# A gated-linear-attention and FFN kernel on 8 cores: the weights' rounding steps and the state's fading change places in the first stage's slots

## The chip, the cores and the metric

The kernel runs on the 8 NeuronCores of one Trainium2 chip. Each core takes one of the 8 sequences and runs the same program; the cores exchange nothing. The metric is device time in microseconds (us) of the slowest core. Engines are named as in the profile: PE is TensorE, DVE is VectorE, ACT is ScalarE, POOL is GpSimd, SP is SyncE, which issues the DMAs.

## The reference, cut to what matters

The input is x of 8 x 1024 x 256 in f32. Four layers follow each other, each on a layer norm of x and added to x.

```
x = x + gated_linear_attention(layernorm(x))   # the first stage, where the change is
x = x + fp4_ffn(layernorm(x))                  # inner size 704
x = x + causal_attention_rope(layernorm(x))    # 16 heads of 16
x = x + fp4_ffn(layernorm(x))                  # the same weights again
```

In the first layer k = sigmoid(x wk), f = 1 - k is the decay of a state of 128 x 128 for each of 2 heads, S = S f + k v, o = q S, and q and k are turned by an angle that is pi times a running sum of signs of f - 1/2. The output is gated, normalised and projected. In the FFN the weights and the inputs are rounded to FP4 in blocks of 16 along the row:

```
scale = max(|block|) / 6;  xn = block / scale
q = nearest of {0, .5, 1, 1.5, 2, 3, 4, 6} to |xn|, times sign(xn), times scale
```

## The kernel before

The 1024 rows of a core are 8 tiles of 128. The first stage is gla_phase. Each engine has a function slot(t, p), and in_slots calls it for t from -2 to 9, so a slot is a piece of program order on every engine, and each engine runs its own list in order and waits on semaphores. Slot t works on several tiles at once: tile t + 1 is projected (z_ps, then gates, running sums, angles), tile t goes through levels 0 to 3 of a blockwise score computation, tile t - 1 through levels 4 to 6, tile t - 2 gets its outputs and state sums, and tile t - 3 is projected out.

A level i works like this. PE computes scores i (L1681, L1682, or L1674, L1675 for the levels 5 and 6) from qq, qs, kk, ks. DVE then makes the next qq and qs (query_level, L1098, L1099), and copies the scores under a mask into att (take_level, L1117; ACT does it for levels 5 and 6, take_direct, L1571). POOL makes the next kk and ks (key_level, L1341, L1342). PE's scores i + 1 wait for all of them. Other names: key_products (POOL, L1324) are products of decays, key_starts (POOL, L1333) makes ks of the next tile, which PE's diagonal (L1651) needs; query_starts (DVE, L1081 to L1091) makes qd, qq, qs of the next tile; gate_output (DVE, L1128 to L1133) takes the outputs of tile t - 2; state_sums (PE, L1722 to L1727) needs the faded state of ACT (fade_state, L1555); project_qk is PE L1739, x16.

Beside this the stage quantises the FFN weights, which lie as rows in memory lent by the attention (att_QT in the profile), in 7 pieces of 640 columns. Piece n is begun in slot n - 1 (the table PIECES). DVE takes the largest, the scales, the division (L1161 to L1186) and the power of two (L1195); ACT makes of it the rounding constant (weights_roundings, L1467 and L1469); POOL adds the constant (weights_shift, L1370) and subtracts it (weights_round, L1376); DVE multiplies by the scale (weights_rescale, L1201). PE turns the finished weights at the end of slot 7 and after (L1787), once all 7 rescalings are done.

What is long and not part of a tile's work are therefore five instructions of 128 x 640 elements a slot, and what sets when they run is only their place in the three slot functions. In the kernel before, ACT's constant of a piece comes at the end of the slot in which the piece began, POOL's addition is the last thing in that same slot, behind key_starts and ahead of the next slot's key_level 4; POOL's subtraction comes in the next slot behind inverse_deviation, and DVE's rescaling at that slot's end, ahead of query_starts. fade_state stands at the end of ACT's slot for tile t - 1.

## Time and profile before

| | |
|---|---|
| median of 3 runs (lowest, highest) | 565.23 us (564.31, 576.75) |
| the profiled execution | 564.29 us, its slowest core spans 562.5 us, the others 560.7 to 562.2 |
| PE busy | 475.4 us (85%) |
| DVE busy | 425.7 us (76%) |
| ACT busy | 257.9 us (46%) |
| POOL busy | 262.0 us (47%) |
| mean granted TensorE clock of the cores | 0.933 to 0.945 |

The first stage lasts about 181 us of the 562.5. A busy share over the whole span says little of it; it is read slot by slot. In the rows below the slots are told by the start of PE's scores 4 (L1681): slot 1 begins so at 38.86 us, slot 2 at 55.32, slot 3 at 73.20, slot 4 at 91.09, slot 5 at 108.96, slot 6 at 128.36 and slot 7 at 144.43. "[1.71 <-POOL ...]" behind an instruction is the time that its engine sat idle before it, and what ended the idle time.

### The profile page before, as it was taken

What the parts mean: (1) busy time and instruction counts of PE and PEld (TensorE: products, weight loads), DVE (VectorE), ACT (ScalarE), POOL (GpSimd) and SP (SyncE); (2) the same over time, 40 slices, a digit from 0 to 9 for tenths busy, and PEclk for the clock granted to TensorE, in tenths of its full rate; (3) what the DMA queues carried; (4) which work ended last, traced back from release to release, by engine and by line L of the source; (5) the groups of instructions that cost most, each with busy time, mean ns of one, the idle gap of its engine ahead of it and who ended that gap; (6) DMA issues with size and microseconds to landing.
All of it is one profiled execution on the core that took longest, in us unless ns stands there. A gap on an engine that the chain in (4) does not pass through costs nothing.

```text
span 562.5 us, 8995 instructions; the slowest of 8 cores (560.7 to 562.5 us)
## 1 busy us (share of the span) xinstructions
PE 475.4 (85%) x2994; PEld 313.6 (56%) x2994; DVE 425.7 (76%) x991; ACT 257.9 (46%) x592; POOL 262.0 (47%) x397
## 2 busy tenths in 40 slices
PE   3577788797976888999999599999999987879996
PEld 3466777787765555665656444444444324546664
DVE  0899999888757889977558978896778622898964
ACT  3644546654354212124688455566576783212111
POOL 3589898888743565775844003000000120566441
PEclk9877888888788989999899989999999998999998
DMA  8920000000001100000000000000000000000000
GB/s 231 260 48 1 1 2 1 2 1 1 1 0 39 38 0 2 0 1 0 1 0 2 2 2 2 2 2 1 1 2 2 2 1 1 0 11 9 19 10 28
DMA packets 8126, 10.27 MB, mean 18 GB/s; under 512 B 969, under 2 KB 7634, under 8 KB 8018
## 3 DMA queue, kind: packets, MB, share of 16 engines
q1 hardware_dynamic: 8082, 9.71, 6.6%
q8 instruction: 24, 0.39, 0.3%
q14 instruction: 20, 0.16, 0.1%
HBM read 8.60 MB, written 1.05 MB: 17 GB/s over the span
## 4 chain that ended last, share of the span: by engine, by line
PE 54%; DVE 25%; issue 9%; POOL 7%; ACT 4%; DMA 0%; DVEq 0%; POOLq 0%; ACTq 0%
PE att_OT_ps L2333 6%; PE att_ST L2316 5%; PE att_MX L2283 5%; PE ffn_shared_ps L770 5%; DVE att_maxes L2146 4%; PE ffn_up_ps L653 3%; PE gla_score_ps L1681 3%; PE gla_z_ps L1739 3%; PE ffn_gate_ps L653 2%; PE ffn_hT_ps L737 2%; DVE front_xn L218 2%; DVE ffn_hq L166 2%; PE ffn_gate_ps L671 2%; DVE ffn_hscale L87 2%; PE ffn_p_misc L681 1%
## 5 line engine op out<-in xcount | busy, mean ns | idle before, releaser
L2146 DVE TENSOR_REDUCE att_maxes<-att_MX 128x1 f32<-128x512 f32 (+3 forms) x176 | 87.0, 555 | 18.4 <-PE att_MX L2286 11.9
L2261 ACT ACTIVATE att_PT<-att_ST 128x512 f32<-128x512 f32 (+3 forms) x192 | 83.2, 493 | 38.2 <-PE att_ST L2319 27.1
L206 POOL TENSOR_SCALAR front_rstd<-front_mv 128x1 f32<-128x1 f32 x16 | 8.2, 512 | 144.9 <-DVE front_mv L200 144.8
L2316 PE MATMUL att_ST<-att_QT,att_KT 128*128 128x512 bf16 (+3 forms) x192 | 60.6, 328 | 2.8 <-ACT att_PT L2261 2.3
L2283 PE MATMUL att_MX<-att_KT,att_QT 128*128 128x512 bf16 (+3 forms) x176 | 56.2, 338 | 3.9 <-DVE att_maxes L2146 3.3
L770 PE MATMUL ffn_shared_ps<-wdT,ffn_hqT 128*128 128x256 f32 x192 | 50.1, 404 | 1.4 <-ACT ffn_hqT L610 0.9
L1681 PE MATMUL gla_score_ps<-gla_qq,gla_kk 128*128 128x64 f32 x160 | 31.5, 323 | 17.1 <-POOL gla_ks L1342 9.1
L653 PE MATMUL ffn_up_ps<-wuT,ffn_xqT 128*128 128x352 f32 x128 | 43.8, 466 | 0.0
L770 PEld LDWEIGHTS ffn_shared_ps<-wdT,ffn_hqT 128*128 128x128 f32 x192 | 34.8, 194 | 15.7 <-issue 6.8
L653 PE MATMUL ffn_gate_ps<-wgT,ffn_xqT 128*128 128x352 f32 x128 | 41.7, 469 | 1.1 <-ACT ffn_xqT L616 1.1
L593 ACT ACTIVATE ffn_silu<-ffn_gate_ps 128x704 f32<-128x704 f32 x16 | 12.1, 757 | 66.5 <-PE ffn_gate_ps L653 60.0
L135 POOL TENSOR_TENSOR ffn_h<-ffn_h,ffn_hmagic 128x704 f32<-128x704 f32 x15 | 25.1, 1674 | 37.4 <-DVE ffn_hmagic L128 37.4
L2333 PE MATMUL att_OT_ps<-att_PT,att_V 128*32 128x512 f32 (+3 forms) x384 | 41.0, 498 | 0.4 <-ACT att_PT L2261 0.4
L1681 PEld LDWEIGHTS gla_score_ps<-gla_qq,gla_kk 128*128 128x128 f32 x160 | 28.9, 229 | 21.1 <-DVE gla_att L1117 10.7
L1098 DVE TENSOR_TENSOR gla_qq<-gla_qq,gla_prod 128x128 f32<-128x128 f32 x56 | 25.6, 458 | 16.0 <-PE gla_score_ps L1682 8.5
L2316 PEld LDWEIGHTS att_ST<-att_QT,att_KT 128*128 128x128 bf16 x192 | 18.4, 97 | 31.1 <-ACT att_PT L2261 22.1
L1341 POOL TENSOR_TENSOR gla_kk<-gla_kk,gla_prod 128x128 f32<-128x128 f32 x55 | 27.2, 494 | 16.9 <-PE gla_score_ps L1682 11.4
L2283 PEld LDWEIGHTS att_MX<-att_KT,att_QT 128*128 128x128 bf16 x176 | 17.1, 98 | 28.5 <-DVE att_maxes L2146 20.8
L653 PEld LDWEIGHTS ffn_gate_ps<-wgT,ffn_xqT 128*128 128x128 f32 x128 | 23.3, 190 | 15.5 <-issue 2.7
L653 PEld LDWEIGHTS ffn_up_ps<-wuT,ffn_xqT 128*128 128x128 f32 x128 | 23.6, 195 | 10.4 <-issue 0.5
L2319 PE MATMUL att_ST<-att_w_mask_k,ident_b 128*128 128x128 bf16 x128 | 27.6, 219 | 0.0
L329 DVE TENSOR_TENSOR ffn_h<-ffn_up_ps,ffn_silu 128x704 f32<-128x704 f32 x16 | 14.3, 892 | 17.5 <-PE ffn_up_ps L653 12.2
(272 smaller groups left out, 1238.7 us busy)
## 6 DMA issues: line engine op xcount, KB each, us to landing
att_KT<-const_fills SPq DMA_DIRECT2D x1, 1024.0 KB, 13.2
att_QT<-const_fills SPq DMA_DIRECT2D x1, 1024.0 KB, 7.8
out<-x_all SPq DMA_DIRECT2D x8, 128.0 KB, 1.7
x_all<-x SPq DMA_DIRECT2D x1, 768.0 KB, 11.6
att_QT<-L_ffn_w_down SPq DMA_DIRECT2D x1, 704.0 KB, 12.3
att_QT<-L_ffn_w_gate SPq DMA_DIRECT2D x1, 640.0 KB, 6.1
att_QT<-L_ffn_w_up SPq DMA_DIRECT2D x1, 640.0 KB, 7.2
gla_mask<-const_level_masks SPq DMA_DIRECT2D x1, 448.0 KB, 11.3
```

The lines of the kernel that those rows point to most:

```text
L135: self.nc.gpsimd.tensor_tensor(q.data[:, p, :], q.data[:, p, :], q.magic[:, p, :], ALU.add).then_inc(self.done[q.name + "_shifted"], 1)
L653: last = nc.tensor.matmul(out[:, a, 0:HALF], xqT[:, p, k, :], wT[:, k, a * HALF:(a + 1) * HALF], start=k == 0, stop=k == KD - 1)
L770: last = nc.tensor.matmul(down_ps, hqT[0:rows, 1 - p, k, :], wdT[0:rows, k, :], start=k == 0, stop=k == HK - 1)
L1098: V.tensor_tensor(second, second, first, ALU.mult)
L1341: G.tensor_tensor(first, first, second, ALU.mult)
L1681: mm(out, kk[:, p, s], halves(qq[:, p, s], L)[:, :, 1, :], start=True, stop=False)
L2146: VE.tensor_reduce(maxes[:, ph, hh, i % HALF_TILES, half:half + 1], MX[:, u % UNIT_RING, 0:unit_keys(i, half)[0]], AX.X, ALU.max).then_inc ...
L2261: A(PT[:, m % 2, hh, cs:QHALF], ST[:, (GROUP * m + hh) % SCORE_RING, cs:QHALF], ACT.Exp, scale=SCALE_B).then_inc(done["exp"], 1)
L2283: last = mm(MX[:, u % UNIT_RING, 0:keys], QT[:, PHASES[ph][0], h, at:at + P], KT[:, h, k_first:k_first + keys], start=True, stop=not masked)
L2316: last = mm(ST[:, n % SCORE_RING, cs:QHALF], KT[:, h, kt * P:(kt + 1) * P], QT[:, qh, h, cs:QHALF], start=True, stop=not diag)
L2319: last = mm(ST[:, n % SCORE_RING, cs:cs + P], ident_b[:, :], w["mask_k"][:, :], start=False, stop=True)
L2333: last = mm(OT_ps[hh * 32:(hh + 1) * 32, cs:QHALF], V[:, kt, at:at + VCOLS], PT[:, m % 2, hh, cs:QHALF], start=kt == 0, stop=kt == HALF_TI ...
```

## The change

Four things move, and nothing is added or taken away. POOL's addition of a piece (weights_shift) comes up to a slot later: in the next slot, between key_level 6 and key_products 4. POOL's subtraction (weights_round) comes one slot later but near its head, right behind key_level 4. DVE's rescaling comes in that same later slot in the middle, behind gate_output and ahead of query_level 6. ACT makes the rounding constants in the next slot behind the angles, and fade_state stands between the gates and the angles of the slot in which its result is used.

```diff
@@ DVE, weights and slot @@
                 if stage == "rescale":
-                    for n in PIECES.get(t - 1, ()):
+                    for n in PIECES.get(t - 2, ()):
                         weights_rescale(n)
...
                 if last and t <= tiles:
                     gate_output(t - 2, p_last)
+                weights(t, "rescale")
                 next_front(t, 2, 3)
...
                     take_level(t, p, 2)
-                weights(t, "rescale")
@@ POOL, slot @@
                     key_level(t - 1, p_late, 4)
+                for n in PIECES.get(t - 2, ()):
+                    weights_round(n)
...
-                for n in PIECES.get(t - 1, ()):
-                    weights_round(n)
...
                     key_level(t - 1, p_late, 6)
+                for n in PIECES.get(t - 1, ()):
+                    weights_shift(n)
...
                     key_starts(t + 1, p_next)
-                for n in PIECES.get(t, ()):
-                    weights_shift(n)
@@ ACT, slot @@
                     gates(t + 1, p_next)
+                if last and t - 2 >= 1 and hands_on(t - 2):
+                    fade_state(t - 2, p_last)
+                if nxt:
                     angles(t + 1, p_next)
+                for n in PIECES.get(t - 1, ()):
+                    weights_roundings(n)
...
                     next_state(t - 2)
-                for n in PIECES.get(t, ()):
-                    weights_roundings(n)
-                if late and t - 1 >= 1 and hands_on(t - 1):
-                    fade_state(t - 1, p_late)
```

POOL's list around the border of two slots reads so before (L1333 is key_starts, L1370 the addition, the pair after it key_level 4, the products those of the next tile):

```order
L1324 TENSOR_TENSOR gla_prod<-gla_prod 128x2
L1333 TENSOR_TENSOR gla_ks<-gla_kk,gla_delta 128x256
L1370 TENSOR_TENSOR att_QT<-att_QT 128x640
L1341 TENSOR_TENSOR gla_kk<-gla_kk,gla_prod 128x16x8
L1342 TENSOR_TENSOR gla_ks<-gla_ks,gla_prod 128x16x8
L1324 TENSOR_TENSOR gla_prod<-gla_prod 128x128
```

and so after the change:

```order
L1324 TENSOR_TENSOR gla_prod<-gla_prod 128x2
L1333 TENSOR_TENSOR gla_ks<-gla_kk,gla_delta 128x256
L1341 TENSOR_TENSOR gla_kk<-gla_kk,gla_prod 128x16x8
L1342 TENSOR_TENSOR gla_ks<-gla_ks,gla_prod 128x16x8
L1376 TENSOR_TENSOR att_QT<-att_QT 128x640
L1324 TENSOR_TENSOR gla_prod<-gla_prod 128x128
```

The addition has left the place between key_starts and key_level 4, and the subtraction of another piece stands behind key_level 4. Further down in POOL's slot, from key_level 6 (the first pair) to key_level 2 (the last pair), the list after the change is:

```order
L1341 TENSOR_TENSOR gla_kk<-gla_kk,gla_prod 128x4x32
L1342 TENSOR_TENSOR gla_ks<-gla_ks,gla_prod 128x4x32
L1370 TENSOR_TENSOR att_QT<-att_QT 128x640
L1324 TENSOR_TENSOR gla_prod<-gla_prod 128x16
L1341 TENSOR_TENSOR gla_kk<-gla_kk,gla_prod 128x64x2
L1342 TENSOR_TENSOR gla_ks<-gla_ks,gla_prod 128x64x2
```

Before, the same rows stood there without L1370. On DVE the two pieces of the difference that repeat slot by slot are these (L1131 and L1133 end gate_output, L1098 and L1099 behind them are query_level 6; L1081 and L1085 are query_starts):

```order
 L1131 BN_STATS gla_ostats<-gla_o 128x6
 L1133 BN_AGGR gla_omv<-gla_ostats 128x2
+L1201 TENSOR_TENSOR att_QT<-att_QT 128x640
 L1098 TENSOR_TENSOR gla_qq<-gla_qq,gla_prod 128x4x32
 L1099 TENSOR_TENSOR gla_qs<-gla_qs,gla_prod 128x4x32
...
 L1099 TENSOR_TENSOR gla_qs<-gla_qs,gla_prod 128x32x4
 L1117 COPY_PREDICATED gla_att<-gla_mask,gla_score_ps 128x32x4
-L1201 TENSOR_TENSOR att_QT<-att_QT 128x640
 L1081 TENSOR_TENSOR gla_qd<-gla_q,gla_delta 128x256
 L1085 TENSOR_TENSOR gla_qq<-gla_q,gla_prod 128x256
```

The rescaling has moved from the slot's end to ahead of query_level 6. PE's list is the same in both kernels.

## Rows read from the trace of the kernel before

**Rows 1.** Busy time of each engine in the slots 1 to 6 (view by stretches).

```profile
core 5: us, PE busy (x) PEld busy (x) DVE busy (x) ACT busy (x) POOL busy (x), PEclk, DMA share, GB/s
...
38.80:55.30 16.50, 12.31 (x86) 10.88 (x87) 16.40 (x39) 5.98 (x17) 15.16 (x28) 0.79 0.00 0
55.30:73.20 17.90, 12.96 (x105) 11.55 (x105) 17.04 (x44) 11.41 (x34) 15.83 (x31) 0.90 0.00 1
73.20:91.10 17.90, 14.99 (x119) 13.54 (x119) 17.07 (x43) 9.93 (x29) 15.88 (x31) 0.90 0.00 1
91.10:109.00 17.90, 14.99 (x119) 13.73 (x119) 16.39 (x43) 10.54 (x31) 16.16 (x31) 0.90 0.01 2
109.00:128.40 19.40, 16.48 (x119) 14.96 (x119) 16.80 (x43) 10.51 (x30) 16.22 (x31) 0.83 0.00 1
128.40:144.40 16.00, 13.81 (x100) 12.07 (x100) 14.09 (x34) 7.43 (x23) 13.46 (x28) 0.84 0.00 1
```

**Rows 2.** Chain that ended last, end of slot 4: start us, us, what.

```profile
105.43 0.87 POOL gla_ks L1333
106.30 1.68 POOL att_QT L1370
...
108.40 0.43 POOL gla_ks L1342
```

**Rows 3.** Who waited for whom, PE, first stage: us in total, times, longest.

```profile
PE gla_score_ps L1681 <- POOL gla_ks L1342: 9.1, 6, 1.7
PE gla_score_ps L1681 <- DVE gla_att L1117: 6.7, 5, 2.3
...
PE gla_score_ps L1674 <- POOL gla_ks L1342: 4.1, 2, 2.1
```

**Rows 4.** PE in order of time: start us, us, instruction, idle before it.

```profile
48.10 0.69 PE L1681 MATMUL gla_score_ps<-gla_qq,gla_kk 128*128 128x64 f32 x2 [0.45 <-DVE gla_att L1117]
...
49.19 3.76 PE L1739 MATMUL gla_z_ps<-gla_xnT,gla_w_qk 128*128 128x128 f32 x16
...
85.28 2.03 PE L1739 MATMUL gla_z_ps<-gla_xnT,gla_w_qk 128*128 128x128 f32 x16
...
102.67 0.33 PE L1681 MATMUL gla_score_ps<-gla_qq,gla_kk 128*128 128x64 f32 x2
...
108.96 0.66 PE L1681 MATMUL gla_score_ps<-gla_qq,gla_kk 128*128 128x64 f32 x2 [1.71 <-POOL gla_ks L1342]
```

**Rows 5.** DVE in order of time, slots 1 and 4.

```profile
43.07 2.08 DVE L1186 TENSOR_TENSOR att_QT<-att_QT 128x640 f32<-128x640 f32 x1
...
47.62 0.43 DVE L1117 COPY_PREDICATED gla_att<-gla_mask,gla_score_ps 128x128 f32<-128x128 int32 x1
...
99.81 0.43 DVE L1117 COPY_PREDICATED gla_att<-gla_mask,gla_score_ps 128x128 f32<-128x128 int32 x1
...
104.19 0.85 DVE L1201 TENSOR_TENSOR att_QT<-att_QT 128x640 f32<-128x640 f32 x1
...
106.51 1.62 DVE L1098 TENSOR_TENSOR gla_qq<-gla_qq,gla_prod 128x128 f32<-128x128 f32 x1
```

**Rows 6.** POOL in order of time, slots 1, 5 and 6.

```profile
42.94 1.54 POOL L1376 TENSOR_TENSOR att_QT<-att_QT 128x640 f32<-128x640 f32 x1
...
122.78 0.53 POOL L1341 TENSOR_TENSOR gla_kk<-gla_kk,gla_prod 128x128 f32<-128x128 f32 x1 [1.11 <-PE gla_score_ps L1682]
...
134.23 0.51 POOL L1341 TENSOR_TENSOR gla_kk<-gla_kk,gla_prod 128x128 f32<-128x128 f32 x1 [1.19 <-PE gla_score_ps L1675]
```

**Rows 7.** ACT in order of time, slot 4.

```profile
94.82 0.42 ACT L1530 ACTIVATE gla_delta<-gla_turn 128x256 f32<-128x256 f32 x1 [2.25 <-DVE gla_turn L1057]
96.91 0.44 ACT L1571 ACTIVATE gla_att<-gla_score_ps 32x64 f32<-32x64 f32 x2 [1.68 <-PE gla_score_ps L1675]
...
104.32 0.83 ACT L1467 ACTIVATE att_QT<-att_QT,gla_minus_one 128x640 f32<-128x640 f32 x1
...
105.83 0.68 ACT L1555 ACTIVATE gla_faded<-gla_state,gla_prod 128x128 f32<-128x128 f32 x2
```

## The prediction, made before the changed kernel ran

> **What bounds the kernel now.** Only the first stage, about 181 us, is touched; what follows it has no instruction moved and should shift as a whole. I read the stretches first, to see which engine fills a slot. From one start of scores 4 to the next it takes 16.5, 17.9, 17.9, 17.9, 19.4 and 16.0 us, slots 1 to 6, and no engine is far from full: in slot 3 DVE is busy 17.07 of 17.90 us, POOL 15.88 and PE 14.99 [rows 1]. Then the chain of waits at a slot's border: POOL makes ks of the next tile (0.87), adds the constant to a weight piece (1.68), and only then makes ks of level 4, on which PE's scores 4 wait [rows 2]. PE sat idle 1.71 us there [rows 4]. The view of PE's waits has six waits on that release, 9.1 us, of which four are 1.71 (they open slots 3 to 6); 4.1 us more are scores 6 of slots 1 and 2, behind POOL's subtraction [rows 3]. DVE's masked copies are waited for five times, 6.7 us [rows 3]. So two of the three full engines are waited for, in turn.
>
> **A term that the busy shares hide.** DVE and POOL hold each other up. At 42.94 POOL's subtraction starts and takes 1.54, and DVE's division of 640 columns started at 43.07 takes 2.08 [rows 5, 6], against 0.85 for DVE's rescaling of the same size [rows 5]: it stood still for 1.2. At 106.51 DVE's L1098 takes 1.62 [rows 5] while POOL's addition runs from 106.30 [rows 2]. So an addition or subtraction on POOL costs DVE up to 1.5 wherever DVE is then at work on two SBUF operands. The Trainium skill says the same in GPSIMD Engine Reference, Key points: the two engines share SBUF interfaces, and POOL contends with VectorE instructions that read two SBUF inputs. That rule speaks against the change, since it makes the new place of the addition matter on DVE; the trace agrees, with 1.62 and 2.08.
>
> **Part by part.**
>
> *The addition leaves the slot's border.* Slots 3 to 6 each opened behind a 1.71 wait. Without the addition, key_level 4 follows key_starts and ks is ready 1.68 sooner; DVE's L1098 there is no longer held either. The slots that end there are 2 to 5. What is late next: PE's own list in front of scores 4, which ended 1.71 sooner, so all of the wait can go, but no more.
>
> *Its new place is in the middle of the slot.* It runs right behind key_level 6, some 7 us into the slot. DVE is then on its way to att of level 1, on which PE's scores 2 wait. Ahead of it DVE also gets the rescaling, 0.85 [rows 5]. So that path grows by up to 1.5 + 0.85 = 2.4, and what the path can bear is the gap between DVE's copy and PE's scores 2. In slot 4 the copy ended at 100.24 and scores 2 began at 102.67 [rows 4, 5]: 2.4 to spare. But DVE follows the earlier border by only part of the 1.7, since it was nearly full. I take 0.6 of 1.71 as given back: 1.1 gained in each of the slots 3 and 4. In slot 5 scores 2 came later (19.4 us slot), the gap is larger, and I take 1.6. Together 3.8. Bounds for these three: nothing, and 3 x 1.7 = 5.1.
>
> *Slot 1 has no such room.* There the copy ended at 48.05, and PE, idle for 0.45, began scores 2 at 48.10 [rows 4, 5]. Everything added to DVE's path shows. Removed from it: the 1.2 that the subtraction cost. Added: the rescaling 0.85, up to 1.5 for the addition, and about 0.8 since the subtraction now stands near the slot's head, where DVE's next query level and POOL's key_level 5 queue behind it. By its order alone that is +1.9, and POOL's small instructions between two long ones of DVE add some 0.5: +2.4. Bounds: 0 (the addition finds DVE waiting) and 1.5 + 0.85 + 0.8 = 3.2. Slot 2 has the same growth, but loses the 2.0 wait of scores 6 and the 1.71 at its end; I count both ways about equal: -0.1, between -1.7 and +1.6.
>
> *Slot 0* loses the subtraction and gets the addition, which now waits for ACT's constant made after the angles: +0.15, between -1 and +0.6.
>
> *Slots 6 and 7 get more work.* The last piece's addition moves from slot 5 to slot 6, and its subtraction from 6 to 7. In slot 6 POOL is idle 1.19 ahead of key_level 6 [rows 6], but the addition stands behind that wait and can't use it. 1.6 more of POOL's time comes ahead of key_level 3 and key_starts, less small idle times of 0.3: +1.3, between 0 and 1.6. Slot 7 has no next tile and much idle time on POOL: +0.2. PE turns the first weights only at the end of slot 7, where the last rescaling, now in the slot's middle, is done.
>
> *ACT's moves cost nothing.* The constants (from 104.32 to 105.83, 1.5 us) go behind the angles, where ACT was idle 1.68 until scores 5; the fading, twice 0.68, goes ahead of the angles, where it was idle 2.25 [rows 7]. Were that cover gone, they would delay xn, g and v by 1.5, and with them PE's project_gate, 1.5 a slot. The end of ACT's list in a slot gets 2.8 shorter, so the next gates may start sooner; they then wait for PE instead, and I count no gain.
>
> Sum without the clock: -3.8 + 2.4 - 0.1 + 0.15 + 1.3 + 0.2 = +0.15 us. In words: the border wins what the first two slots and slot 6 lose.
>
> *The clock.* In slots 3 to 5 the granted clock is 0.90, 0.90 and 0.83 of full [rows 1]: part of each slot runs at 1.2 GHz, the rest at 2.4. The price shows in project_qk, 3.76 us for 16 matmuls at 49.19 and 2.03 at 85.28 [rows 4]. With the 1.71 gaps gone PE is idle less ahead of these stretches, which may keep the clock up. If it does, at 0.90 of 17.9 us one slot has 3.6 us at the low level and PE could be 1.8 faster in it, but DVE and POOL, at 16 to 17 us of work, let only some 0.4 of it through. I take -1.2 for the three slots, between 0 and -3.
>
> Against the profiled execution, 564.29, this gives 564.29 + 0.15 - 1.2 = 563.2 us. The median of the runs shown is 565.23, 0.9 above it; if the runs after scatter as before, the median may be that much higher, which the range takes in.
>
> **Rivals.**
>
> *The border's gain comes whole.* For it: four waits of 1.71 and two of about 2 on PE, all behind exactly the two instructions that leave [rows 3], and 2.4 of room in slot 4. Against it: DVE's 17.07 busy of 17.90. If the addition mostly finds DVE on PSUM operands or waiting, 4 x 1.71 = 6.8 is gained, less 1.3 in slot 6 and about 0.2 each in 0, 1 and 7, plus 1.2 by the clock: 564.3 - 6.8 + 1.9 - 1.2 = 558.2.
>
> *DVE becomes the bound.* This is the one on the other side. In every slot DVE stands still behind the addition for 1.5 and has the rescaling ahead of the copy of level 1. For it: slot 1, with no room at all, and 17.04, 17.07 busy in slots 2 and 3. Against it: these busy times hold the standstills that go (1.3 at the border). It decides where DVE reaches the copy of level 1 more than 2.4 later in its slot than before. Then slots 3 to 5 gain nothing, slots 1 and 2 lose 2.4 and 1.6, slot 6 1.3, with slots 0 and 7 0.35: 564.3 + 5.6 = 569.9.
>
> *The change does what it says and POOL is as full as ever.* POOL's work of 16 us a slot stays; a slot of 17.9 can't fall under it. That is no rival in time for slots 2 to 4, where I gain 1.1 at most, and limits the first rival to 1.7 to 2.0 a slot.
>
> **How the numbers follow.** I give my forecast, gains and losses that nearly cancel, from 560.5 to 567, a chance of 0.58; the whole gain 0.20; DVE as the bound 0.20; anything else 0.02. The range from 558.5 to 569 cuts into each rival's tail, and leaves out no more than 2 in 10. Two per cent, about what a measurement of this kernel can tell from no change, is 11.3 us: faster means under 553.9, slower over 576.5. Every term at its good bound gives about -5.1 - 1.7 - 1 - 3 = -10.8 us, and at its bad bound +3.2 + 1.6 + 0.6 + 1.6 + 0.2 = +7.2. So faster 0.02, same 0.96, slower 0.02.
>
> **What would show it.** Right: no 1.71 waits on POOL's L1342 ahead of scores 4 in slots 3 to 6; slots 3 to 5 of 16.8, 16.8 and 17.8 us; slot 1 of some 19 us with a wait of PE on DVE's L1117 ahead of scores 2; slot 6 of 17.3; a DVE instruction of 1.5 or more beside each L1370. Wrong: slot 1 no longer than 16.5 (then the first rival), slots 3 and 4 still at 17.9 with PE waiting on DVE (then the second), or ACT waited for ahead of project_gate. A changed time behind the first stage would be none of these.

## The result, and the profile after

The changed kernel takes 562.02 us (median; lowest 560.44) beside 566.38 us for the kernel before. In some executions of either kernel the cores of one die run at a lower clock and take some per cent longer; the medians contain these executions, and the ratio leaves them out. It is 0.9952, with an interval of 0.9935 to 0.9969: 2.7 us gained, far inside 2 per cent. The profiled execution took 561.57 us, its slowest core spans 559.8.

The view by stretches of the kernel after, core 3, its slowest, in the same slots as in [rows 1]; the two stretches at 139.84 and 147.64 halve slot 7, and the last stretch is the rest up to the first matmul of the FFN:

```profile
38.99:56.28 17.29, 12.99 (x86) 11.28 (x87) 15.64 (x39) 6.03 (x17) 14.88 (x28) 0.70 0.00 0
56.28:73.93 17.65, 13.44 (x104) 12.40 (x105) 15.99 (x42) 8.69 (x25) 15.83 (x31) 0.81 0.00 1
73.93:90.70 16.77, 14.01 (x121) 12.16 (x119) 15.72 (x42) 11.07 (x34) 16.07 (x31) 1.00 0.01 1
90.70:107.25 16.55, 13.94 (x118) 12.15 (x119) 16.15 (x43) 10.59 (x32) 15.85 (x31) 1.00 0.00 1
107.25:123.83 16.58, 13.94 (x119) 12.16 (x119) 16.18 (x43) 10.61 (x32) 15.88 (x31) 1.00 0.01 2
123.83:139.84 16.01, 13.05 (x100) 11.61 (x101) 13.72 (x35) 9.76 (x30) 15.55 (x28) 0.89 0.00 1
139.84:147.64 7.80, 7.80 (x46) 7.10 (x45) 5.72 (x15) 1.21 (x5) 5.77 (x14) 0.50 0.01 2
147.64:155.54 7.90, 6.42 (x48) 5.75 (x48) 3.45 (x12) 2.58 (x9) 4.70 (x13) 0.85 0.00 0
155.54:179.51 23.97, 16.71 (x112) 13.09 (x110) 16.59 (x43) 10.66 (x30) 8.69 (x16) 0.88 0.01 2
```

Slots 3 to 5 were 17.9, 17.9 and 19.4 us at a granted clock of 0.90, 0.90 and 0.83; they are 16.77, 16.55 and 16.58 at 1.00. Slot 7 now begins at 139.84 and not at 144.43, 4.6 us earlier. But the first matmul of the FFN begins at 179.51 where it began at 181.56 before, so 2.5 us of the 4.6 are given back between them. What follows the first stage is as long as ever, 380.3 us against 380.9.

PE's waits of the kernel after, from 30 to 230 us:

```profile
PE gla_score_ps L1681 <- POOL gla_ks L1342: 6.7, 5, 2.6
PE gla_score_ps L1681 <- DVE gla_att L1117: 6.5, 5, 1.6
...
PE gla_bank L1764 <- ACT gla_o L1457: 4.4, 2, 3.5
PE gla_score_ps L1674 <- DVE gla_qs L1099: 2.9, 1, 2.9
PE gla_score_ps L1674 <- POOL gla_ks L1342: 1.9, 2, 1.6
```

The four waits of 1.71 that opened slots 3 to 6 [rows 3] are gone. Two longer waits ahead of scores are new: 2.9 us for DVE's L1099 ahead of scores 6 in slot 2, where PE waited 1.96 for POOL before, and 2.6 us for POOL. PE at the end of slot 6, and POOL's addition in the middle of it:

```profile
136.40 0.66 PE L1681 MATMUL gla_score_ps<-gla_qq,gla_kk 128*128 128x64 f32 x2 [2.61 <-POOL gla_ks L1342]
...
136.93 0.67 PE L1681 MATMUL gla_score_ps<-gla_qq,gla_kk 128*128 128x64 f32 x2
```

```profile
128.90 2.11 POOL L1370 TENSOR_TENSOR att_QT<-att_QT 128x640 f32<-128x640 f32 x1
```

Scores 3 of slot 6 wait 2.61 us for POOL, whose list is full with the last piece's addition there. Behind it each pair of scores takes 0.66 and not 0.41: PE runs at 1.2 GHz, and it stays so through the first half of slot 7 (0.50 above). The same half in the kernel before, on core 4 and on core 5, its slowest:

```profile
146.11:153.91 7.80, 7.57 (x72) 6.81 (x72) 5.74 (x19) 1.59 (x6) 5.96 (x16) 1.00 0.01 2
```

```profile
144.43:152.23 7.80, 7.80 (x53) 7.20 (x54) 5.46 (x16) 0.81 (x3) 4.81 (x13) 0.67 0.01 2
```

In 7.8 us PE got through 72 matmuls at full clock before, on seven of the eight cores, and through 53 on the slowest; after the change it gets through 46 at half clock on seven cores. That is where the gain went. From the start of slot 7 to the FFN the median of the cores took 34.9 us before and takes 39.6. The eighth core after the change, core 5, has the same wait of 2.61, but its clock is back at 0.99 in the first half of slot 7, and it takes 36.9. So the wait does not always cost the same.

Where PE waited 1.71 at the borders, POOL's two long operations now lie otherwise beside DVE's. POOL and DVE in slot 4 of the kernel after:

```profile
90.41 1.59 POOL L1376 TENSOR_TENSOR att_QT<-att_QT 128x640 f32<-128x640 f32 x1
97.38 1.53 POOL L1370 TENSOR_TENSOR att_QT<-att_QT 128x640 f32<-128x640 f32 x1
```

```profile
91.03 0.42 DVE L1044 SCALAR_TENSOR_TENSOR gla_q<-gla_z_ps,gla_sig 128x256 f32<-128x256 f32 x1 [0.23 <-ACT gla_sig L1488]
91.37 0.81 DVE L1161 TENSOR_REDUCE att_QT<-att_QT 128x40 f32<-128x640 f32 x1
95.75 0.85 DVE L1186 TENSOR_TENSOR att_QT<-att_QT 128x640 f32<-128x640 f32 x1
97.53 2.07 DVE L1201 TENSOR_TENSOR att_QT<-att_QT 128x640 f32<-128x640 f32 x1
```

At the slot's head the subtraction finds DVE on an operand in PSUM and on a reduction with one input, and holds up nothing. In the middle the addition finds the rescaling, which takes 2.07 and not its 0.85. So the two meet once in such a slot, and DVE stands still for 1.2; before, they met twice, at the border (DVE's L1098 takes 1.62) and at the division. There DVE paid in slots 1 and 3 (2.08 [rows 5] and 2.09), and POOL in slots 2, 4 and 5, where the division had begun first (2.2 to 2.3 for the subtraction).

### The profile page after: what moved, and what is told of

Read it like the earlier page. It is cut to its first block, busy times and chain, and to the rows that moved or that the text cites. A ratio compares the mean times of both kernels' runs of the same rounds, so it can differ in the third digit from the quotient of the medians.

```text
span 559.8 us, 8995 instructions; the slowest of 8 cores (556.0 to 559.8 us)
## 1 busy us (share of the span) xinstructions
PE 474.0 (85%) x2994; PEld 310.1 (55%) x2994; DVE 420.0 (75%) x991; ACT 257.0 (46%) x592; POOL 261.5 (47%) x397
## 4 chain that ended last, share of the span: by engine, by line
PE 50%; DVE 23%; POOL 15%; issue 7%; ACT 4%; DMA 0%; DVEq 0%; POOLq 0%; ACTq 0%
PE att_OT_ps L2333 6%; PE att_MX L2283 5%; PE att_ST L2316 5%; PE ffn_shared_ps L770 4%; DVE att_maxes L2146 4%; PE ffn_up_ps L653 3%; PE gla_z_ps L1739 3%; POOL gla_kk L1341 3%; POOL gla_ks L1342 3%; PE ffn_gate_ps L653 3%; POOL gla_prod L1324 2%; PE ffn_hT_ps L737 2%; POOL att_QT L1370 2%; DVE ffn_hq L166 2%; PE gla_score_ps L1681 2%
## 5 line engine op out<-in xcount | busy, mean ns | idle before, releaser
L2146 DVE TENSOR_REDUCE att_maxes<-att_MX 128x1 f32<-128x512 f32 (+3 forms) x176 | 87.1, 556 | 18.4 <-PE att_MX L2286 11.9
L770 PE MATMUL ffn_shared_ps<-wdT,ffn_hqT 128*128 128x256 f32 x192 | 48.4, 393 | 1.4 <-ACT ffn_hqT L610 0.9
L653 PE MATMUL ffn_up_ps<-wuT,ffn_xqT 128*128 128x352 f32 x128 | 45.2, 478 | 0.0
L653 PE MATMUL ffn_gate_ps<-wgT,ffn_xqT 128*128 128x352 f32 x128 | 43.4, 484 | 1.1 <-ACT ffn_xqT L616 1.1
L1681 PEld LDWEIGHTS gla_score_ps<-gla_qq,gla_kk 128*128 128x128 f32 x160 | 27.2, 219 | 21.5 <-DVE gla_att L1117 18.6
L1098 DVE TENSOR_TENSOR gla_qq<-gla_qq,gla_prod 128x128 f32<-128x128 f32 x56 | 22.3, 397 | 13.0 <-PE gla_score_ps L1682 7.6
```

The lines of the kernel that those rows point to most:

```text
L653: last = nc.tensor.matmul(out[:, a, 0:HALF], xqT[:, p, k, :], wT[:, k, a * HALF:(a + 1) * HALF], start=k == 0, stop=k == KD - 1)
L770: last = nc.tensor.matmul(down_ps, hqT[0:rows, 1 - p, k, :], wdT[0:rows, k, :], start=k == 0, stop=k == HK - 1)
L1098: V.tensor_tensor(second, second, first, ALU.mult)
L1681: mm(out, kk[:, p, s], halves(qq[:, p, s], L)[:, :, 1, :], start=True, stop=False)
L2146: VE.tensor_reduce(maxes[:, ph, hh, i % HALF_TILES, half:half + 1], MX[:, u % UNIT_RING, 0:unit_keys(i, half)[0]], AX.X, ALU.max).then_inc ...
```

## The experiments

### The whole change again, and each part alone

The changed kernel ran again beside three others. The first undoes all but one thing: of the kernel before, only POOL's addition is moved, to the place behind key_level 4.

```diff
 POOL, slot, against the kernel before
                 if late:
                     key_level(t - 1, p_late, 4)
+                for n in PIECES.get(t - 1, ()):
+                    weights_shift(n)
...
                     key_starts(t + 1, p_next)
-                for n in PIECES.get(t, ()):
-                    weights_shift(n)
```

> The changed kernel once more, unaltered, as the yardstick for the other runs of this chip. Both theories expect 0.995 of the kernel before, some 2.8 us less, with slots 3 to 5 at 16.8, 16.6 and 16.6 us and slot 7 (from its scores 4 to the first weight turns) at a low clock.

> The kernel before with one thing moved: POOL's addition of a piece stands directly behind the next slot's key_level 4 instead of ahead of it. Subtraction, rescaling, constants and fading stay where they were. Theory 1, the wait at the slot's border is what paid, and with the gap gone PE's clock stays up: the waits of PE on POOL's L1342 ahead of scores 4 in slots 3 to 6 fall from 1.71 us to under 0.3, slots 3 to 5 take 16.6 to 17.2 us, and the kernel gains 1 to 4 us on before, since slots 1 and 2 keep their 2 us waits ahead of scores 6. Rival, POOL is full with 16 us a slot and it needs the subtraction at the slot's head and ACT's shorter list too: slots 3 to 5 stay above 17.5 us and the time is within 0.5 us of before.

The changed kernel gave 561.79 us, ratio 0.9949 [0.9936, 0.9963]: the same. The addition alone gave 558.98 us, **0.9885 [0.9856, 0.9915]**, over twice the gain of the whole change, and more than the 4 us that were expected at most. Its stretches (core 7), slots 2 to 7:

```profile
53.52:70.00 16.48, 13.03 (x104) 11.67 (x105) 14.82 (x43) 9.75 (x28) 15.78 (x31) 0.90 0.00 1
70.00:86.75 16.75, 13.54 (x120) 12.17 (x119) 15.77 (x42) 10.34 (x31) 16.05 (x31) 1.00 0.00 1
86.75:103.44 16.69, 13.60 (x118) 12.15 (x119) 15.75 (x43) 10.39 (x32) 15.99 (x31) 1.00 0.01 2
103.44:120.14 16.70, 13.60 (x118) 12.16 (x119) 15.76 (x43) 10.39 (x32) 16.00 (x31) 1.00 0.01 1
120.14:135.93 15.79, 12.90 (x100) 11.70 (x101) 12.97 (x35) 8.71 (x28) 14.68 (x29) 0.87 0.00 1
135.93:151.63 15.70, 14.21 (x96) 12.85 (x95) 8.27 (x25) 4.53 (x16) 8.95 (x23) 0.69 0.00 1
```

Slots 3 to 5 are as short as in the changed kernel. Slot 2 is 1.2 shorter than in the changed kernel and slot 1, of 16.44, 0.85; in the median of the eight cores it is 0.8 and 0.3. In slots 3 to 5 the rest of the change brings 0.3 us more (49.9 us for the three against 50.1), so nearly all that they gain comes from taking the addition out of the border. Against the changed kernel the median core is also 0.6 shorter in slot 6 and 2.6 shorter from slot 7 to the FFN (37.0 and 39.6), though core 7 shown here has 39.6 too. That last difference is the largest, and it goes with the clock in slot 7, which is 0.97 on two cores and 0.68 to 0.87 on the others.

The next run puts DVE's rescaling back to the slot's end, with the rest as changed:

```diff
 DVE, slot, against the changed kernel
-                weights(t, "rescale")
                 next_front(t, 2, 3)
...
                     take_level(t, p, 2)
+                weights(t, "rescale")
```

> The changed kernel, but with DVE's rescaling back at the slot's end, ahead of query_starts (for the same piece as in the changed kernel). Theory 1, DVE's path to the copy of level 1 bounds slots 1 and 2, and the 0.85 us of the rescaling lie on it: slots 1 and 2 together 0.8 to 1.7 us shorter than in the changed kernel, slots 3 to 5 unchanged or 0.3 longer each, since there DVE's end of slot is what scores 4 wait for; in sum 0 to 1.5 us less than the changed kernel. Rival, POOL's list alone sets those slots: slots 1 and 2 unchanged within 0.2 us, slots 3 to 5 longer by up to 0.85 each, 1 to 2.5 us more than the changed kernel.

561.5 us, 0.9950 [0.9938, 0.9963], equal to the changed kernel. Slots 3 to 5 are the same to 0.01 (16.76, 16.56, 16.57), slots 1 and 2 are 0.3 shorter each, and slot 6 is 14.87 and not 16.01. In the steady slots 3 to 5 the rescaling's place is therefore free: in this run it is L1098 that stands still beside the addition (1.54), in the changed kernel it is the rescaling. What slots 1, 2 and 6 gain here is not lost again up to the FFN (39.3 us from slot 7 on, against 39.6); behind the first stage the median core takes 1.3 longer (381.5 against 380.2), and the slowest core begins slot 0 1.3 later than the slowest of the changed kernel. Why, the runs don't show.

Then ScalarE's part, with constants and fade as in the kernel before:

```diff
 ACT, slot, against the changed kernel
                     gates(t + 1, p_next)
-                if last and t - 2 >= 1 and hands_on(t - 2):
-                    fade_state(t - 2, p_last)
-                if nxt:
                     angles(t + 1, p_next)
-                for n in PIECES.get(t - 1, ()):
-                    weights_roundings(n)
...
                     next_state(t - 2)
+                for n in PIECES.get(t, ()):
+                    weights_roundings(n)
+                if late and t - 1 >= 1 and hands_on(t - 1):
+                    fade_state(t - 1, p_late)
```

> The changed kernel with ScalarE's part undone: the rounding constants stand at the end of the slot in which the piece began, and the fade at the end of ACT's slot for tile t - 1. Theory (the prediction's zero for ACT's moves): the time is that of the changed kernel, 562.0 within 0.7 us, and its slots 3 to 5 stay at 16.5 to 16.8 us. Rival (the shorter end of ACT's list helps the next tile's gates, or the constants now come late for POOL in the middle of the slot): more than 1 us apart from the changed kernel, longer if ACT's shorter list helped, shorter if POOL waited for the constants.

561.99 us, 0.9947 [0.9929, 0.9965]: ScalarE's moves neither cost nor bring time (slots 4 and 5 are 0.15 longer without them).

### Where the subtraction stands

Starting from the run with the late rescaling, the subtraction goes back behind inverse_deviation, some 3 us ahead of the addition:

```diff
 POOL, slot, against the run with the late rescaling
                     key_level(t - 1, p_late, 4)
-                for n in PIECES.get(t - 2, ()):
-                    weights_round(n)
...
                     inverse_deviation(t + 2, (p + 2) % DEEP)
+                for n in PIECES.get(t - 2, ()):
+                    weights_round(n)
```

> The run that had the changed kernel with the rescaling back at its slot's end, and in addition POOL's subtraction no longer at the slot's head behind key_level 4 but behind inverse_deviation, as in the kernel before, one slot later than there. Theory (a long POOL operation at the head delays key_level 5 and what queues behind it): slots 1 and 2, which took 16.8 and 17.2 us with the subtraction at the head, get 0.3 us or more shorter each, and the time is 560.0 to 561.2. Rival (the subtraction's place is free, and what cost slots 1 and 2 was the addition in mid-slot): 561.5 within 0.6 us. A second rival: scores 6 wait for POOL again in slots 1 and 2, and it is 1 us or more longer.

568.22 us, 1.0049 [1.0028, 1.0070]: slower than the kernel before, and some 6 us behind the run that it starts from. None of the expectations had this size. The second rival had the direction and its sign came, as PE waits 2.13 and 1.96 for POOL ahead of scores 6 in slots 1 and 2, but slot 1 is no longer than before this move; the 6 us are lost in slots 2 to 6, 0.9 to 1.6 in each. DVE and POOL in its slot 4:

```profile
96.84 2.08 DVE L1186 TENSOR_TENSOR att_QT<-att_QT 128x640 f32<-128x640 f32 x1
99.85 1.62 DVE L1098 TENSOR_TENSOR gla_qq<-gla_qq,gla_prod 128x128 f32<-128x128 f32 x1
```

```profile
96.70 1.54 POOL L1376 TENSOR_TENSOR att_QT<-att_QT 128x640 f32<-128x640 f32 x1
99.78 1.55 POOL L1370 TENSOR_TENSOR att_QT<-att_QT 128x640 f32<-128x640 f32 x1
```

DVE stands still twice within 5 us, and POOL spends 3 of these 5 on the weights ahead of key_level 2. Slots 2 to 5 take 18.2, 18.4, 17.7 and 18.0 us (core 7); the 18.4 had a granted clock of 0.98, so it is not the clock. How much of this is DVE's two standstills and how much is POOL's delay of its own keys is not told apart. The addition in the middle of the slot, the place that the change gives it, is only borne because the subtraction has left the middle. The two moves on POOL belong together; the addition alone could have gone to the head instead.

### What the two operations cost in all

```diff
 POOL, weights_shift and weights_round, against the changed kernel
-                G.tensor_tensor(ffn_rows[:, c], ffn_rows[:, c], magic, ALU.add)
+                c = slice(c.start, c.start + 16)
+                G.tensor_tensor(ffn_rows[:, c], ffn_rows[:, c], magic[:, 0:16], ALU.add)
 (the subtraction alike)
```

> The changed kernel with POOL's addition and subtraction of the rounding constant on 16 of the 640 columns of each piece (most of the rounding of the weights is left out): what the two operations cost in all, wherever they stand. Theory (POOL's list and what DVE loses beside it are what the steady slot of 16.6 us is made of): slots 3 to 5 fall under 15.5 us and the time by 6 us or more, to 556 or less. Rival (DVE's own list of 15.7 to 16.2 busy us holds the slot): slots 3 to 5 stay at 16.0 to 16.6, and the time falls by less than 4 us.

550.8 us, 0.9744 [0.9715, 0.9773]. DVE in order of time:

```profile
87.71 0.86 DVE L1186 TENSOR_TENSOR att_QT<-att_QT 128x640 f32<-128x640 f32 x1
89.50 0.79 DVE L1201 TENSOR_TENSOR att_QT<-att_QT 128x640 f32<-128x640 f32 x1
103.33 0.85 DVE L1186 TENSOR_TENSOR att_QT<-att_QT 128x640 f32<-128x640 f32 x1
```

A slot is 103.33 - 87.71 = 15.62 us, and the rescaling takes 0.79. The two take 0.21 and 0.27 on POOL, so 2.6 us are out of each slot; the steady slot falls by only 0.95, to between the two expectations. The time falls by 11: in the median of the cores 2.4 up to the start of slot 1, 2.0 in slots 1 and 2 together, 3.0 in slots 3 to 5, 1.9 in slot 6 and 2.5 from there to the FFN. So in slots 1 to 5 the two operations cost 1.0 a slot of the 2.6 that POOL spends on them, and in slot 6 about twice that.

### The clock

Four runs put useless transposes of the identity into PE's list where it waits. They leave PE's waits for its scores as they are and change what PE does ahead of them; they add one wait, for ACT to have copied the turned keys out of the bank that the transposes write. First the kernel before, with its border as it was:

```diff
 PE, slot, against the kernel before
                 if now:
                     diagonal(t, p)
+                if 3 <= t <= 6:
+                    pe.wait_ge(done["kT"], t - 1)
+                    for _ in range(6):
+                        nc.tensor.transpose(kT_ps[:, 0:P], ident[:, :], ident[:, :])
                 if late:
                     scores(t - 1, p_late, 4)
```

> The kernel before with 6 transposes of the identity added to TensorE's list at the head of slots 3 to 6, between the diagonal and scores 4, where PE waited 1.71 us for POOL's ks; the result of the six is not used, and the wait for POOL and all of POOL's and DVE's order stay as they were. It asks how much of what the border costs is the clock. Theory (most of it: the idle stretch is followed by 1.2 GHz in slots 3 to 5, where the granted clock is 0.90, 0.90 and 0.83): with PE busy for some 0.8 of the 1.7 us the granted clock of slots 3 to 5 rises to 0.95 or more, those slots take 17.0 to 17.5 us, and the time is 2 to 4 us under that of the kernel before. Rival (the border costs by its wait alone): the clock may rise, but the slots stay at 17.7 to 17.9 and the time within 0.7 us.

562.0 us, 0.9954 [0.9931, 0.9978]: 2.6 us less by doing more, as much as the whole change gained (0.9952). Its stretches (core 5), slots 3 to 5, and PE at the border ahead of slot 4:

```profile
73.67:91.00 17.33, 14.43 (x126) 12.80 (x125) 16.63 (x43) 10.75 (x32) 15.55 (x29) 1.00 0.01 1
91.00:107.95 16.95, 14.27 (x124) 12.80 (x125) 16.78 (x43) 10.50 (x31) 16.04 (x31) 1.00 0.01 2
107.95:124.92 16.97, 14.27 (x125) 12.80 (x125) 16.80 (x43) 10.52 (x31) 16.06 (x31) 1.00 0.01 1
```

```profile
89.90 0.88 PE L1802 MATMUL gla_bank<-ident 128*128 128x128 f32 x6 [0.62 <-ACT gla_ksT L1445]
91.00 0.41 PE L1681 MATMUL gla_score_ps<-gla_qq,gla_kk 128*128 128x64 f32 x2 [0.22 <-POOL gla_ks L1342]
```

Idle and filled time together are 0.62 + 0.88 + 0.22 = 1.72 us, the wait of before. POOL's addition still stands ahead of ks, yet the slots take 17.3, 17.0 and 17.0 and not 17.9, 17.9 and 19.4; in the median of the cores the three take 51.3 together and not 55.0. The theory holds: most of the border's price was the clock behind the idle stretch. The kernel before shows the same across its cores. Slot 3 on core 4, slot 3 on core 0 and slot 4 on core 4, one program with the same instructions:

```profile
73.65:91.05 17.40, 13.63 (x118) 12.24 (x119) 16.70 (x43) 10.85 (x32) 16.06 (x31) 1.00 0.00 1
```

```profile
72.15:91.92 19.77, 16.86 (x119) 15.24 (x119) 16.67 (x43) 10.34 (x30) 16.21 (x31) 0.81 0.00 1
```

```profile
91.05:110.51 19.46, 16.54 (x119) 15.03 (x119) 16.78 (x43) 10.21 (x30) 16.22 (x31) 0.83 0.01 2
```

Next the changed kernel, with 10 transposes (1.29 us) where PE was idle 2.61:

```diff
 PE, slot, against the changed kernel
+                if t == CHUNKS - 2:
+                    pe.wait_ge(done["kT"], t - 1)
+                    for _ in range(10):
+                        nc.tensor.transpose(kT_ps[:, 0:P], ident[:, :], ident[:, :])
                 if now:
                     scores(t, p, 3)
```

> The changed kernel with 10 transposes of the identity added to TensorE's list in slot 6, ahead of scores 3, into a bank that is then free; their result is not used. There PE sat idle 2.6 us behind POOL, and the stretch behind it, to the end of slot 7, ran partly at 1.2 GHz (granted clock 0.89 and 0.68). Theory (the idle stretch lets the clock fall, and the low clock costs slot 7 and what follows 2 us or more): with PE busy there the granted clock of slot 7 rises above 0.80 and the time falls by 1.5 to 3 us, to 559 to 560.5. Rival (the clock falls for the load in front, or slot 7 is slow for its own work): the same clock and the time of the changed kernel within 0.7 us, or up to 1 us more for the added work.

559.43 us, 0.9890 [0.9860, 0.9920]. Its stretches (core 1, the fastest of the eight), slot 6, slot 7 and the rest up to the FFN:

```profile
120.73:135.64 14.91, 12.91 (x110) 11.18 (x111) 14.19 (x36) 9.41 (x29) 14.45 (x28) 1.00 0.00 1
135.64:151.34 15.70, 13.03 (x109) 11.97 (x110) 10.35 (x30) 6.76 (x21) 12.14 (x28) 0.89 0.00 1
151.34:171.60 20.26, 14.66 (x93) 11.82 (x93) 15.45 (x40) 8.40 (x22) 7.77 (x14) 0.92 0.06 16
```

In the median of the cores slot 6 is 1.1 shorter (14.9) and what follows it up to the FFN 3.7 (36.0, and 39.6 without the filler). Seven of eight cores then span 549.8 to 553.6 us, 4 to 8 under the same cores of the changed kernel; the eighth falls to 0.79 of the clock behind slot 7, spans 558.2 and sets the time. That is why the time gained some 2.6 (of the medians) to 3.5 us (of the ratios) and not 5. The theory holds: the clock behind this one wait costs slot 6 and what follows 4.8 us in the median core.

### The last piece

The last piece's addition stands in slot 6, where POOL has no room; here it goes into slot 7, directly ahead of its subtraction:

```diff
 POOL, slot, against the changed kernel
                 for n in PIECES.get(t - 2, ()):
+                    if t == CHUNKS - 1:
+                        weights_shift(n)
                     weights_round(n)
...
                 for n in PIECES.get(t - 1, ()):
-                    weights_shift(n)
+                    if t != CHUNKS - 2:
+                        weights_shift(n)
```

> The changed kernel, but the last piece's addition is made in slot 7, just ahead of its subtraction there, instead of in slot 6. Theory 1, the addition in slot 6 makes PE wait 2.6 us for POOL's level 3 keys, and the low clock that follows this gap costs slot 7 some 2 us more: PE's wait ahead of scores 3 in slot 6 falls to 1.5 us or less, slot 6 takes 14.5 to 15 us instead of 16.0, slot 7 loses nothing or 0.5, and the kernel is 1 to 3 us faster than the changed one. Rival, slot 7's low clock comes whatever slot 6 does and POOL's added work in slot 7 is paid instead: within 0.5 us of the changed kernel.

558.63 us, 0.9897 [0.9883, 0.9912], 3.2 us better than the changed kernel. Its slot 6 (core 5):

```profile
124.26:138.01 13.75, 11.94 (x100) 10.69 (x101) 13.05 (x35) 9.46 (x30) 12.98 (x27) 0.96 0.00 1
```

13.75 where the changed kernel had 16.01: one addition, of 2.11 us there, cost slot 6 2.3. About 1.1 of it is the clock, as the run with 10 transposes has the addition in its place and takes 14.9. The same was then added to the version with only the addition moved, with rescaling and subtraction of the last piece in slot 7 too:

```diff
 POOL, slot, against the version with only the addition moved
+                if t == CHUNKS - 1:
+                    for n in PIECES.get(t - 2, ()):
+                        weights_shift(n)
+                        weights_round(n)
                 for n in PIECES.get(t - 1, ()):
-                    weights_shift(n)
+                    if t != CHUNKS - 2:
+                        weights_shift(n)
...
                 for n in PIECES.get(t - 1, ()):
-                    weights_round(n)
+                    if t != CHUNKS - 2:
+                        weights_round(n)
 DVE, weights
-                    for n in PIECES.get(t - 1, ()):
-                        weights_rescale(n)
+                    for n in PIECES.get(t - (2 if t == CHUNKS - 1 else 1), ()):
+                        if t != CHUNKS - 2:
+                            weights_rescale(n)
```

> The kernel before with only POOL's addition moved behind the next slot's key_level 4, as in the run that did this alone (558.98 us), and for the last piece POOL's addition and subtraction and DVE's rescaling in slot 7 and not in slot 6. Theory (the last piece's POOL work in slot 6 is what delays its key_starts, so that moving it gives the same 2 to 4 us here as it gave the changed kernel, since slot 7 has free time on POOL): slot 6 falls from 15.4 to about 14 us, and the time is 555.5 to 557.5. Rival (both edits gained the same thing, the one gap of PE ahead of slot 7): 558.5 to 559.5. Second rival (the last rescaling now comes late for PE's turned weights): over 560.

561.0 us, 0.9924 [0.9891, 0.9957]: no gain, a loss if anything. The number is the second rival's, but not for its reason: at the turned weights PE's only wait of 1 us or more is 1.10 for ACT, as in the changed kernel. In the profiled execution the cores span 548.5 to 557.5. Six of them run slot 7 at 0.98 of the clock and take 35.9 us from there to the FFN; cores 4 and 7 run it at 0.71 and 0.72, take 40.2 and 39.9, and set the time. Why these two fall is not shown. The last two runs added transposes as above: 16 and 12 ahead of scores 6 in slots 1 and 2, and 12 and 8 ahead of scores 3 in slots 6 and 7 (in the second version 8 and 12 there, and 6 more ahead of scores 6 in slot 7).

> The kernel before with only POOL's addition moved behind the next slot's key_level 4 (558.98 us when it was run alone), and transposes of the identity, not used, in TensorE's idle stretches behind POOL: 16 and 12 ahead of scores 6 in slots 1 and 2 (idle 3.2 and 2.2 us there), 12 and 8 ahead of scores 3 in slots 6 and 7 (idle 2.2 and 1.5). Theory (the clock falls behind such stretches): slots 6 and 7 run at 0.95 or more, the slot 1 at 0.85 or more, and the time is 552 to 556. Rival (the slowest of the eight cores falls to the low clock in the first stage's end in any case, as one core did in the run with 10 transposes): 557 to 559.

> The version with POOL's addition behind key_level 4 and the last piece's rounding in slot 7 (561.0 us, its cores from 548.5 to 557.5 in the profile), with transposes of the identity, not used, in TensorE's idle stretches: 16 and 12 ahead of scores 6 in slots 1 and 2, 8 and 12 ahead of scores 3 in slots 6 and 7, and 6 ahead of scores 6 in slot 7. Theory (the spread of its cores is the clock alone): the cores lie within 3 us, and the time is 549 to 554. Rival (a slow core stays): 556 or more.

The first, on the version with only the addition moved, gave 558.26 us, 0.9870 [0.9843, 0.9897]: the lowest time of all versions that do the whole work, but not apart from 558.98 without the transposes, and the rival's time, not the theory's. Slots 6 and 7 ran at 1.00 on all eight cores, as expected; slot 1 became 17.5 long, and slot 3 or 4 of some cores 17.3 and more. The profiled one spans 548.7 to 553.6, the timed ones were 2 to 3 us longer. The second gave 561.99 us, 0.9939 [0.9915, 0.9963], and its theory falls: its cores span 552.5 to 560.1. PE in slot 7 there (core 5):

```profile
143.48 0.22 PE L1680 MATMUL gla_score_ps<-gla_qq,gla_kk 128*32 128x32 f32 x2 [2.28 <-POOL gla_ks L1343]
144.37 0.66 PE L1687 MATMUL gla_score_ps<-gla_qq,gla_kk 128*128 128x64 f32 x2 [0.37 <-POOL gla_ks L1343]
```

With addition and subtraction both behind key_level 4 of slot 7, key_level 5 comes 3.2 us later; scores 5 wait 2.28 for it, the transposes all stand elsewhere, and the clock falls there instead. Without the transposes PE came to scores 5 later and waited 1.26 there (core 5). The gap had moved, not gone. Whether a filler ahead of scores 5 would mend it was not tried.

## Why the prediction was right, and where it was not

The time was forecast as 563.2, 1.1 under the profiled execution of before, and is 562.0, 2.7 gained by the ratio; it lies in the range. The mechanism at the border held; but the sum is close by luck, because larger misses cancel: slots 1 and 6 were priced 2.9 too high, and what follows slot 6 2.3 too low. The third column goes from slowest core (5) to slowest core (3), the last from the median of the eight cores to the median, and its terms need not add up:

| term | forecast | measured, slowest | measured, median |
|---|---|---|---|
| all ahead of slot 1 | +0.15 | +0.13 | -0.04 |
| slot 1 | +2.4 | +0.83 | -0.46 |
| slot 2 | -0.1 | -0.23 | +0.31 |
| slots 3 to 5, with the clock | -3.8 and -1.2 | -1.12, -1.32, -2.82: -5.26 | -5.1 |
| slot 6 | +1.3 | -0.06 | -1.6 |
| slot 7 up to the FFN | +0.2 | +2.54 | +4.75 |
| behind it | 0 | -0.65 | -0.8 |

The two columns differ because the kernel before has its low clock in other slots from core to core: four cores took 18.57 us in slot 1, at 0.72, where the slowest took 16.46, and six took 17.6 to 17.7 in slot 6, where the slowest took 16.1.

**The border.** The 1.71 waits are gone, as said, and the three slots' sum of -5.0 is right to 0.3. How it was made up is wrong. The run with the wait kept and the clock raised gives the split: 17.89, 17.87 and 19.40 became 17.33, 16.95 and 16.97 by the clock, -3.9 together, and the change took another 0.4 to 0.6 from each, -1.35 (in the medians -3.7 and -1.4). The step that failed is the one that let only 0.4 a slot of the clock's gain through DVE and POOL: the clock was mis-sized at -1.2, the wait at -3.8. A PE at half speed is late with scores for DVE and POOL all through the stretch, so their busy 16 to 17 us gave no floor.

**Slot 1.** The term of +2.4 was too large. The copy of level 1 ended 9.19 us into the slot before (47.62 + 0.43 [rows 5]) and 10.16 after (48.72 + 0.43), so DVE's path grew by 1.0. The rescaling's share is 0.3, as the run without it shows. The addition was counted at up to 1.5 on DVE, and it does cost DVE 1.3 here. DVE, POOL and PE in slot 1 of the kernel after:

```profile
46.96 1.62 DVE L1098 TENSOR_TENSOR gla_qq<-gla_qq,gla_prod 128x128 f32<-128x128 f32 x1
```

```profile
46.71 1.72 POOL L1370 TENSOR_TENSOR att_QT<-att_QT 128x640 f32<-128x640 f32 x1
```

```profile
49.86 0.66 PE L1681 MATMUL gla_score_ps<-gla_qq,gla_kk 128*128 128x64 f32 x2 [0.67 <-POOL gla_ks L1342]
```

The subtraction's new place was counted at 0.8, but at the slot's head it meets nothing that it holds up. And the forecast had the wrong engine: ahead of scores 2 PE waits for POOL, whose keys come behind the addition, and not for DVE's copy. Of the +0.83 some is the clock again: on core 7, with 0.80 where core 3 had 0.70, slot 1 took 16.94, +0.48 against 16.46 at 0.79.

**Slot 6 and slot 7.** The price of the last addition in slot 6 was right in kind: 2.3 (16.01 against 13.75), of which some 1.1 is the clock and some 1.2 the wait itself, where I had 1.3. It does not show in slot 6, since that slot too won what the others won (13.75 against 16.07 before), which the forecast did not grant it. And what PE's wait for POOL does to the clock there was left out: the clock stood in the sum only as a gain, in slots 3 to 5. From slot 7 to the FFN the slowest core lost 2.5 and the median core 4.75, where I had +0.2; with transposes in the 2.61 gap the median core has 3.7 of it back. This is the step that failed worst, and it is what gave back half of the gain or more: 4.6 won up to slot 7 on the slowest core, 6.8 on the median.

**The rest.** ScalarE's moves cost nothing: shown. Two signs came as said, no 1.71 waits and a DVE instruction of 1.6 us or more beside each addition; in slots 2 to 5 it was the rescaling (1.9 to 2.1) and not L1098. Three did not: slot 1 took 17.3 and not 19 us, slot 6 16.0 and not 17.3, and slot 5 16.6 and not 17.8. The rival with DVE as the bound didn't come: DVE was busy 15.7 to 16.2 in slots 3 to 5, less than before. The rival with the whole gain, 558.2, is about what the addition alone gives when it goes to the slot's head (558.98). Against the forecast's bound of 1.5 for the addition, the place at the head costs DVE nothing.

## What to carry to other kernels

Count a wait of the matmul engine twice, once for itself and once for the clock behind it, and look for where the change makes a new idle stretch, not only for the ones it removes; a few useless transposes in the gap tell the two prices apart in one run. Before moving a long GpSimd operation, list what VectorE does at the new place: here a reduction and an operand in PSUM were free company, two inputs in SBUF were not, and two such meetings within 5 us, with POOL's own 3 us beside them, made the slots 1.2 to 1.6 us longer than one meeting. With eight cores the slowest one sets the time, so a version that brings seven cores down by 5 us can gain half of it.

## What the runs showed of the hardware

The standstill goes both ways, and the one that starts first is not slowed. DVE and POOL of the kernel before, slots 3 and 4:

```profile
77.41 2.09 DVE L1186 TENSOR_TENSOR att_QT<-att_QT 128x640 f32<-128x640 f32 x1
...
95.41 0.86 DVE L1186 TENSOR_TENSOR att_QT<-att_QT 128x640 f32<-128x640 f32 x1
```

```profile
77.28 1.54 POOL L1376 TENSOR_TENSOR att_QT<-att_QT 128x640 f32<-128x640 f32 x1
...
95.47 2.19 POOL L1376 TENSOR_TENSOR att_QT<-att_QT 128x640 f32<-128x640 f32 x1
```

POOL ahead by 0.13: it takes 1.54 and the division 2.09. DVE ahead by 0.06: the division takes 0.86 and POOL 2.19. The later one loses about what the other had left. The Trainium skill has this in SBUF — State Buffer, section on the two separate sides: the pair of ports that the two share is held by one instruction to its end, and the other waits. By that rule it hangs on an order of 0.1 us which of the two pays, and the trace agrees. The slot's length did not hang on it here: slots 3 and 4 took 17.90 and 17.86 us.

Idle stretches of 1.71 us stood ahead of slots at 0.90, 0.90 and 0.83 of the clock. One of 2.61 us stood ahead of some 14 us at 1.2 GHz on seven cores, though PE had no pause in the first half of slot 7 (busy 7.80 of 7.80 us), and ahead of a slot 7 whose first half ran at 0.99 on the eighth. Waits of 1.16 to 1.34 us in slots 3 to 5 of the changed kernel left the clock at 1.00. What decides between them is not shown. With 6 transposes, 0.88 us in all, inside the 1.71, the clock stayed at 2.4 GHz through three slots.
